# Two graph layers on eight cores: plain float32 for the first two tiles of h, the last y in halves, and the symmetric row tiles loaded from POOL's queue

## The chip, the cores and the metric

One Trainium2 chip; the kernel runs on all 8 NeuronCores, each with the same program and its own rotation of the feature columns. There is no traffic between cores. The metric is the device time of the slowest core in microseconds. Engines are called by their short names: PE (TensorE), DVE (VectorE), ACT (ScalarE), POOL (GpSimd), SP (SyncE).

## The reference, cut to what matters

```python
# x: [2048, 512], adj: [2048, 2048], all float32; weight [512, 512], bias [512]
def norm(x):                       # layer norm without scale, then relu
    m = mean(x, axis=-1); v = var(x, axis=-1)
    return maximum((x - m) / sqrt(v + 1e-5), 0)

h = norm(x)
x = x + adj @ (h @ weight) + bias                  # layer 1
g = norm(x)
s = (adj + adj.T) * 0.5 + eye
deg = sum(s, axis=1); dinv = where(deg > 0, deg ** -0.5, 0)
x = x + adj @ ((dinv[:, None] * s * dinv[None, :]) @ g)   # layer 2
```

## The kernel before, in words

**Layer 1** is computed on every core in full, as (adj @ h) @ weight with float32r matmuls. Each float32 operand is split into a high part (ACT copies it to float32r) and a low part (DVE subtracts the high part), and each product is three matmuls: high x high, high x low, low x high (`three`, L353 to L355). h has 16 tiles of 128 rows. The adjacency comes in 32 *groups* of 512 KB, one per *step* s = 8 b + g: b is one of 4 blocks of 512 output rows, g one of 8 pairs of h tiles. A step is 24 matmuls of 512 columns into four PSUM banks (`layer1`). `split_a(s)` on ACT and on DVE makes `a_hi`, `a_lo` of a group (two buffers; ACT waits until PE is done with step s - 2). After 8 steps, `split_t` on both engines splits the four columns c of the result, and `times_w(b)` multiplies by the weights, 48 matmuls, whose first four wait for `t_lo` of c = 0 to 3. `take_x1(t)` on DVE then adds the residual and takes the statistics of the next norm.

**The head.** x comes in nine pieces (`HEAD`: tiles 0, 1, then pairs), each followed by a piece of the adjacency on SP's queue. For a piece, DVE takes statistics (`bn_stats`, `end_stats`), ACT the root (`root_head`), DVE finishes 1/sqrt (`end_rstd`), ACT writes relu(x - mean) into `h_raw` (`center`) and then `h_hi`, DVE `h_lo` (`split_h`). From piece 3 on the statistics of the next piece stand between the dependent steps of `end_rstd`. Group 0 is loaded and split in halves; POOL does one of the subtractions (L340). 48 small matmuls (L414) keep PE busy before the first step.

**Layer 2** computes only the core's own 64 columns in plain float32. Each of 16 row tiles t of the symmetric matrix is built from two halves of adj and two of its transpose (`load_sum`, `load_tr`: 512 KB each): `add_sym(t)` on DVE adds them in place and sums the rows. The transpose has three buffers, `tr_raw`, so `load_tr` of half j waits for `sym_added` j - 2. `make_g` makes the own columns of g, `add_z_tile(t)` on PE adds g' s into z. z tiles are put between the steps of layer 1, in the order that PE's program gives. At the end z is copied by ACT, turned by PE (`turn_z`), scaled by DVE, and multiplied by the adjacency: y, 64 matmuls over the groups in the order `LAST`, the last ones b = 3. Each y block is copied (ACT), turned and folded (PE), added to x (DVE) and stored (SP).

**Queues.** All DMAs are issued by SP, in one order written by hand, in which a wait holds back what stands behind it. POOL adds the bias to x1's rows for b = 1 to 3, four tiles at a time (L347), once g of the block before is ready.

## Time and profile before

| | |
|---|---|
| runs of the kernel | 301.41 us median of 3 (301.13 to 302.19) |
| profiled execution | 301.66 us |
| its span, first to last instruction, slowest core (6) | 299.3 us (all cores 298.0 to 299.3) |
| TensorE busy | 288.4 us (96%) |
| VectorE busy | 175.8 us (59%) |
| ScalarE busy | 73.7 us (25%) |
| GpSimd busy | 26.0 us (9%) |
| DMA | 69.74 MB, 233 GB/s over the span, all from SP's queue |
| granted TensorE clock | 1.000 to 0.997 of full speed, by core |

A start and a duration in the timeline are in us from the first instruction. A matmul's recorded duration includes filling the array, so neighbours overlap and only the distance between starts tells the rate. PE busy means that some matmul is recorded as running.

### The profile page before, as it was taken

To read this page: it belongs to the slowest core of one execution; us is meant where nothing else is said; L and a number is where in the kernel's file an instruction comes from. 1 tells how busy PE (TensorE), PEld (TensorE's weight loads), DVE (VectorE), ACT (ScalarE), POOL (GpSimd) and SP (SyncE) were. 2 spreads that over 40 slices of the span, in tenths; PEclk is the share of its full clock that TensorE was granted. 3 is DMA by queue.
4 is the path that set the end of the run, shared out by engine and by line. 5 is a ranking of instruction groups with operands and counts; after the bars stand their busy time and mean duration, and the time that the engine had idled before them with its cause. 6 is when DMAs were issued, how large, how long until landed. Compare 5 with 4: busy or idle time off the path is not lost.

```text
span 299.0 us, 4343 instructions; the slowest of 8 cores (298.0 to 299.3 us)
## 1 busy us (share of the span) xinstructions
PE 288.4 (96%) x1408; PEld 210.5 (70%) x1408; DVE 175.8 (59%) x367; ACT 73.7 (25%) x111; POOL 26.0 (9%) x19
## 2 busy tenths in 40 slices
PE   7878999999999999999999999999999999999995
PEld 7756888778857858888758678888588887344442
DVE  2789997899578344878911636879614756310100
ACT  4568785500130112301112214011111120100100
POOL 0100000000036000003700000009000000000000
PEclk9999999999999999999999999999999999999999
DMA  5999799948951899991269998628999999991001
GB/s 121 340 305 280 227 310 315 301 161 262 331 194 57 241 306 330 349 271 54 70 221 302 286 253 290 196 45 226 248 313 342 354 350 318 301 336 52 20 18 35
DMA packets 22997, 69.74 MB, mean 233 GB/s; under 512 B 2240, under 2 KB 5312, under 8 KB 22976
## 3 DMA queue, kind: packets, MB, share of 16 engines
q1 hardware_dynamic: 22976, 69.48, 74.1%
q8 instruction: 11, 0.18, 0.2%
q14 instruction: 10, 0.08, 0.1%
HBM read 68.94 MB, written 0.52 MB: 232 GB/s over the span
## 4 chain that ended last, share of the span: by engine, by line
PE 70%; DMA 11%; DVE 9%; issue 6%; SPq 2%; ACT 2%; DVEq 0%; ACTq 0%
PE acc L353 17%; PE acc L354 16%; PE acc L355 16%; PE acc L405 10%; PE acc L461 9%; DMA a_raw<-adj_t 5%; DMA tr_raw<-adj_t_rows 3%; DMA xb<-x 2%; PE acc L436 1%; DVE a_lo L596 1%; DVE stats L600 1%; DVE sum_raw L731 1%; DVE h_lo L645 1%; DVE t_lo L689 1%; SPq L227 1%
## 5 line engine op out<-in xcount | busy, mean ns | idle before, releaser
L353 PE MATMUL acc<-a_hi,h_hi 128*128 128x512 f32 x256 | 100.6, 393 | 3.6 <-DVE h_lo L645 3.5
L354 PE MATMUL acc<-a_lo,h_hi 128*128 128x512 f32 x256 | 99.7, 389 | 0.0
L355 PE MATMUL acc<-a_hi,h_lo 128*128 128x512 f32 x256 | 99.6, 389 | 0.0
L353 PEld LDWEIGHTS acc<-a_hi,h_hi 128*128 128x128 f32 x256 | 48.0, 188 | 18.7 <-issue 8.9
L355 PEld LDWEIGHTS acc<-a_hi,h_lo 128*128 128x128 f32 x256 | 48.1, 188 | 10.2
L596 DVE TENSOR_TENSOR a_lo<-a_raw,a_hi 128x1024 fp32r<-128x1024 f32 x27 | 36.3, 1343 | 31.8 <-ACT a_hi L482 31.7
L354 PEld LDWEIGHTS acc<-a_lo,h_hi 128*128 128x128 f32 x256 | 48.1, 188 | 9.7
L482 ACT CAST a_hi<-a_raw 128x1024 fp32r<-128x1024 f32 x27 | 28.3, 1048 | 91.4 <-PE acc L355 86.7
L731 DVE SCALAR_TENSOR_TENSOR sum_raw<-sum_raw,tr_raw 128x1024 f32<-128x1024 f32 x27 | 37.6, 1413 | 10.7 <-DMA tr_raw<-adj_t_rows 9.4
L347 POOL TENSOR_TENSOR xb<-xb,bias_sb 128x512 f32<-128x512 f32 x12 | 23.9, 2023 | 176.1 <-DVE xb L766 176.1
L405 PE MATMUL acc<-sum_raw,xb 128*64 128x512 f32 x108 | 27.4, 597 | 0.5 <-DVE xb L766 0.5
L353 PE MATMUL acc<-w_hi,t_hi 128*128 128x512 f32 x64 | 25.2, 393 | 0.5 <-DVE t_lo L689 0.5
L355 PE MATMUL acc<-w_hi,t_lo 128*128 128x512 f32 x64 | 24.9, 389 | 0.0
L354 PE MATMUL acc<-w_lo,t_hi 128*128 128x512 f32 x64 | 24.9, 389 | 0.0
L461 PE MATMUL acc<-late,xb 128*64 128x512 f32 x104 | 23.5, 593 | 0.5 <-DVE xb L827 0.5
L405 PEld LDWEIGHTS acc<-sum_raw,xb 128*64 128x64 f32 x108 | 8.2, 136 | 15.7 <-issue 15.7
L834 DVE TENSOR_TENSOR late<-acc,xb 128x256 f32<-128x256 f32 x4 | 1.7, 424 | 26.8 <-PE acc L436 26.8
L461 PEld LDWEIGHTS acc<-late,xb 128*64 128x64 f32 x104 | 8.6, 137 | 12.6 <-issue 12.6
L353 PEld LDWEIGHTS acc<-w_hi,t_hi 128*128 128x128 f32 x64 | 12.0, 188 | 4.0 <-issue 1.7
L355 PEld LDWEIGHTS acc<-w_hi,t_lo 128*128 128x128 f32 x64 | 12.0, 188 | 2.5
L689 DVE TENSOR_TENSOR t_lo<-acc,t_hi 128x512 fp32r<-128x512 f32 x16 | 10.9, 688 | 4.9 <-ACT t_hi L505 4.9
L354 PEld LDWEIGHTS acc<-w_lo,t_hi 128*128 128x128 f32 x64 | 12.0, 188 | 2.4
(75 smaller groups left out, 195.0 us busy)
## 6 DMA issues: line engine op xcount, KB each, us to landing
tr_raw<-adj_t_rows SPq DMA_DIRECT2D x31, 512.0 KB, 9.6
a_raw<-adj_t SPq DMA_DIRECT2D x27, 512.0 KB, 7.1
sum_raw<-adj SPq DMA_DIRECT2D x27, 512.0 KB, 9.4
late<-adj_t SPq DMA_DIRECT2D x26, 512.0 KB, 13.7
xb<-x SPq DMA_DIRECT2D x7, 512.0 KB, 8.7
xb<-adj SPq DMA_DIRECT2D x5, 512.0 KB, 9.0
tr_raw<-adj_t SPq DMA_DIRECT2D x3, 512.0 KB, 9.6
sum_raw<-weight SPq DMA_DIRECT2D x4, 256.0 KB, 6.2
```

The source lines that it names most:

```text
L227: sp.dma_start(sum_half(t, h), sum_half(t, h, adj[t, h, :, :])).then_inc(sum_in[SYM_BUFS[t][h]], 16)
L347: nc.gpsimd.tensor_tensor(xb[:, t, :], xb[:, t, :], bias_sb[:, :], ALU.add)\
L353: nc.tensor.matmul(dst, wh, mh, start=first, stop=False)
L354: nc.tensor.matmul(dst, wh, ml, start=False, stop=False)
L355: return nc.tensor.matmul(dst, wl, mh, start=False, stop=last)
L405: ins = nc.tensor.matmul(dst, g_own[:, t, :], mov, start=t == 0, stop=t == NT - 1)
L436: ins = nc.tensor.matmul(acc[half:half + OWN, to, i * n:(i + 1) * n], of[:, i, half:half + OWN], by, start=True, stop=True)
L461: ins = nc.tensor.matmul(acc[OWN * k:OWN * (k + 1), Y_BANK[b], :], z_own[:, GK * g + k, :], view[:, k * BW:(k + 1) * BW], start=g == 0, st ...
L482: nc.scalar.copy(a_hi[:, s % 2, :], view).then_inc(a_hi_ready, 1)
L596: nc.vector.tensor_tensor(a_lo[:, s % 2, :], raw_slot(s)[0], a_hi[:, s % 2, :].bitcast(FP32), ALU.subtract).then_inc(a_lo_vec, 1)
L689: nc.vector.tensor_tensor(t_lo[:, c, :], acc[:, bank(b, c), :], t_hi[:, c, :].bitcast(FP32), ALU.subtract)\
L731: nc.vector.scalar_tensor_tensor(both, both, 1.0, sum_half(t, h, view), ALU.mult, ALU.add, accum_out=rowsum[:, t, h:h + 1])\
```

## The change: what it does

- Step 0 uses no splits: `h_plain` holds tiles 0 and 1 of h in float32 (in a buffer of `sum_raw` that is free then), and PE runs 8 plain float32 matmuls on it and the raw group 0 instead of 24 float32r ones. The splits of the two tiles, needed from step 8 on, are made after the head. POOL's and DVE's first half splits go.
- The small matmuls at the start are 32 instead of 48.
- In the head DVE's order for pieces 2 to 4 puts one statistic behind each `split_h`; from piece 5 they stand inside `end_rstd` as before. EPS is added inside `end_rstd`. ACT copies group 2 earlier. The weights are loaded one piece later.
- Behind step 7, ACT and DVE do `split_t` before `split_a(8)`, and the bias additions follow all four. `take_x1(0)`, `(1)` come ahead of `add_sym(1)`; `split_a(11)` ahead of `degrees(0)`.
- SP loads x, weights, all groups in order, and the late groups. POOL issues all loads of the symmetric tiles, and its bias additions stand among them.
- z tiles 0 and 1 follow step 11 instead of 10, tiles 2 and 3 step 14 instead of 13.
- `turn_z(0)` goes one z tile forward in PE's order, ahead of `add_z(14, 1)`.
- y of b = 3 is computed in two halves of 256 columns, each copied, turned, added and stored by itself.

```diff
 RAWS, TRS, SUMS = 3, 3, 9
-WARM_UP = 48
+WARM_UP = 32
...
+Y_PARTS = [(0, 0, BT), (1, 0, BT), (2, 0, BT), (3, 0, 2), (3, 2, BT)]
...
+    h_plain = sum_raw[:, 8, :].rearrange("p (t d) -> p t d", d=D)
...
+        def split_count(t):
+            return t - 1 if t >= 2 else NT - 1 + t
...
@@ -218,25 +224,8 @@
                 if s >= STEPS1 - 4:
                     sp.wait_ge(*step_done(STEPS1 - NG + (s - STEPS1 + 4) // 2))
                 elif s >= RAWS:
-                    sp.wait_ge(*low_done(s - RAWS))
-                    if s == RAWS:
-                        sp.wait_ge(a_lo_pool, 1)
+                    sp.wait_ge(*(step_done(0) if s == RAWS else (a_lo_ready, s - RAWS)))
                 sp.dma_start(view, adj_t[s // NG, s % NG, :, :]).then_inc(of, 16)
...
-                if i == 4:
+                if i == 5:
                     for c in range(ND):
                         sp.dma_start(w_raw[:, c, :], w_tiles[c, :, :]).then_inc(w_in, 16)
             sp.dma_start(bias_sb[:, :], bias.broadcast_to([P, D])).then_inc(bias_in, 16)
-            load_sym(0)
-            load_sum(1, 0)
-            load_tr(1, 0)
-            load_sum(1, 1)
-            for s in range(NG, NG + RAWS):
+            for s in range(NG, STEPS1):
                 load_group(s)
-            load_tr(1, 1)
...
+            def load_sum(t, h):
+                pool.dma_start(sum_half(t, h), sum_half(t, h, adj[t, h, :, :])).then_inc(sum_in[SYM_BUFS[t][h]], 16)
+            def load_tr(t, h):
+                j = half_index(t, h)
+                view, of, _ = tr_slot(j)
+                if TRS <= j < 2 * NT - 1:
+                    pool.wait_ge(sym_added, j - TRS + 1)
+                pool.dma_start(view, adj_t_rows[t, h, :, :]).then_inc(of, 16)
+            def load_sym(t):
+                for h in range(2):
+                    load_sum(t, h)
+                    load_tr(t, h)
+            def add_bias(b):
                 for t in range(BT * b, BT * (b + 1)):
                     nc.gpsimd.tensor_tensor(xb[:, t, :], xb[:, t, :], bias_sb[:, :], ALU.add)\
                       .then_inc(pool_biased, 1)
+            pool.wait_ge(x_in[-1], 16)
+            load_sym(0)
+            load_sum(1, 0)
+            load_tr(1, 0)
+            load_sum(1, 1)
+            pool.wait_ge(h_lo_ready, NT)
+            load_sum(2, 0)
+            load_tr(1, 1)
+            load_tr(2, 0)
+            load_sum(2, 1)
+            pool.wait_ge(w_lo_ready, ND)
+            load_sum(3, 0)
+            load_tr(2, 1)
+            load_tr(3, 0)
+            load_sum(3, 1)
+            load_tr(3, 1)
+            pool.wait_ge(stats_taken, BT)
+            load_sym(4)
+            pool.wait_ge(bias_in, 16)
+            for b in (1, 2):
+                t = BT * b
+                pool.wait_ge(z_added, t - 3)
+                load_sym(t + 1)
+                add_bias(b)
+                for u in (2, 3, 4):
+                    pool.wait_ge(z_added, t - 4 + u)
+                    load_sym(t + u)
+            pool.wait_ge(stats_taken, 3 * BT)
+            load_sym(14)
+            pool.wait_ge(z_added, 9)
+            load_sym(13)
+            add_bias(NB - 1)
+            pool.wait_ge(z_added, 10)
+            load_sym(15)
...
-                    pe.wait_ge(*low_done(s))
+                    pe.wait_ge(a_lo_ready, s)
                 def part(c, k):
                     t, m, n = GK * g + k, slice(c * P, (c + 1) * P), slice(k * BW, (k + 1) * BW)
-                    if s == 0 and c == 0:
-                        pe.wait_ge(*((a_lo_pool, 1) if k == 0 else low_done(0)))
-                    if b == 0 and c == 0:
-                        pe.wait_ge(h_lo_ready, t + 1)
+                    if s == 0:
+                        if c == 0:
+                            pe.wait_ge(first_in[k], 16)
+                            pe.wait_ge(plain_ready, k + 1)
+                        return nc.tensor.matmul(acc[:, bank(b, c), :], h_plain[:, k, m], a_raw[:, 0, n],
+                                                start=t == 0, stop=False)
+                    if c == 0 and (b == 0 or g == 0):
+                        pe.wait_ge(h_lo_ready, split_count(t))
                     if t == 0 and BT * b + c >= len(RING):
...
-                    if b > 0 and g == 2:
+                    if (b, g) in ((1, 3), (2, 2), (3, 2)):
                         add_z_tile(BT * b - 4)
                         add_z_tile(BT * b - 3)
-                    if 0 < b < NB - 1 and g == 5:
+                    if (b, g) in ((1, 6), (2, 5)):
                         add_z_tile(BT * b - 2)
                         add_z_tile(BT * b - 1)
                 times_w(b)
...
             ins.then_inc(z_bank_done, 1)
-            for t in range(NT - BT, NT - 1):
-                add_z(t, 1)
+            add_z(NT - 4, 1)
+            add_z(NT - 3, 1)
             turn_z(0)
+            add_z(NT - 2, 1)
             add_z(NT - 1, 1).then_inc(z_bank_done, 1)
-            for u, (b, g) in enumerate(LAST):
-                if u == 2:
-                    turn_z(1)
+            def last(u, cols, to):
...
+            whole, n = slice(0, BW), len(LAST) - NG
+            for u in range(n):
+                if u == 2:
+                    turn_z(1)
+                last(u, whole, Y_BANK[LAST[u][0]])
+                if LAST[u] == (1, NG - 1):
+                    turn_y(0)
+                if LAST[u] == (2, 2):
+                    turn_y(1)
+            for h in range(2):
+                if h:
+                    pe.wait_ge(y_copied, 1)
+                for g in range(NG):
+                    last(n + g, slice(h * BW // 2, (h + 1) * BW // 2), Y_BANK[h - 1])
+                    if g == 4 and h == 0:
+                        turn_y(2)
+                    if g == 4 and h == 1:
+                        pe.wait_ge(y_copied, NB)
+                        pe.wait_ge(z_ready, 2)
+                        turn(TURN_BANK[NB - 1], uppers[:, NB - 1, :, 0:P], fold, y_turned, (0, 1))
+            pe.wait_ge(y_copied, NB + 1)
+            pe.wait_ge(y_ready, 1)
+            turn(TURN_BANK[0], uppers[:, NB - 1, :, 0:P], fold, y_turned, (2, 3))
...
+            for t in range(2):
+                root_head(t)
+                center(t, t)
+                act.wait_ge(centered, t + 1)
+                act.wait_ge(rstd_ready, t + 1)
+                nc.scalar.activation(h_plain[:, t, :], h_raw[:, t, :], ACT.Copy, scale=rstd[:, t:t + 1])\
+                  .then_inc(plain_ready, 1)
             split_a(1)
             for i in range(2, len(HEAD)):
                 c0, c1 = HEAD[i]
                 root_head(i)
                 for t in range(c0, c1):
                     center(i, t)
-                if i > 2:
+                if i > 3:
                     split_a(i - 1)
                 for t in range(c0, c1):
                     split_h(i, t)
+                if i == 2:
+                    split_a(2)
                 if i >= len(HEAD) - ND:
                     split_w(i - len(HEAD) + ND)
+            for t in range(2):
+                act.wait_ge(plain_ready, t + 1)
+                nc.scalar.copy(h_hi[:, t, :], h_plain[:, t, :]).then_inc(h_hi_ready, 1)
...
             for b in range(1, NB):
                 n = NG * b
-                split_a(n)
+                if b > 1:
+                    split_a(n)
                 for c in range(ND):
                     split_t(b - 1, c)
+                if b == 1:
+                    split_a(n)
                 split_a(n + 1)
                 if b > 1:
                     root_deg(b - 1)
                     root_x1(b, BT * (b - 1), BT * b)
                 split_a(n + 2)
+                split_a(n + 3)
                 if b == 1:
                     root_deg(0)
                     root_x1(1, 0, BT)
-                for i in range(3, NG):
+                for i in range(4, NG):
                     split_a(n + i)
...
+            for i, (b, t0, t1) in enumerate(Y_PARTS):
+                act.wait_ge(y_done, i + 1)
+                nc.scalar.copy(uppers[:, b, t0:t1, 0:P],
+                               acc[:, Y_BANK[b if t0 == 0 else 0], t0 * P:t1 * P].rearrange("p (t m) -> p t m", m=P))\
                   .then_inc(y_copied, 1)
...
                 c0, c1 = HEAD[i]
-                v, r, a, m = rt[:, 0, c0:c1], rt[:, 2, c0:c1], rt[:, 3, c0:c1], rt[:, 4, c0:c1]
+                v, r, a, m = mv[:, c0:c1, 1], rt[:, 2, c0:c1], rt[:, 3, c0:c1], rt[:, 4, c0:c1]
...
-            split_h(0)
             dve.wait_ge(x_in[1], 16)
             end_stats(1, bn_stats(1))
             end_rstd(1)
             dve.wait_ge(x_in[2], 16)
             bn_stats(2)
-            first_half()
-            split_h(1)
             end_stats(2, bn_stats(3))
-            end_rstd(2)
-            split_a(1)
-            split_h(2)
-            dve.wait_ge(x_in[3], 16)
-            bn_stats(4)
-            split_h(3)
-            end_stats(3, bn_stats(5))
-            for i in range(3, len(HEAD)):
+            for i in (2, 3, 4):
+                c0 = HEAD[i][0]
+                end_rstd(i)
+                split_a(i - 1)
+                split_h(c0)
+                dve.wait_ge(x_in[i + 1], 16)
+                bn_stats(c0 + 2)
+                split_h(c0 + 1)
+                end_stats(i + 1, bn_stats(c0 + 3))
+            for i in range(5, len(HEAD)):
                 c0, c1 = HEAD[i]
                 after = HEAD[i + 1] if i + 1 < len(HEAD) else None
                 bn = end_rstd(i, after)
@@ -683,17 +691,15 @@
                     split_h(t)
                 if i >= len(HEAD) - ND:
                     split_w(i - len(HEAD) + ND)
+            for t in range(2):
+                dve.wait_ge(h_hi_ready, split_count(t))
+                nc.vector.tensor_tensor(h_lo[:, t, :], h_plain[:, t, :], h_hi[:, t, :].bitcast(FP32),
+                                        ALU.subtract).then_inc(h_lo_ready, 1)
...
             add_sym(0)
             for b in range(1, NB):
                 n, t = NG * b, BT * b
-                split_a(n)
-                split_t_add_bias(b - 1)
-                split_a(n + 1)
+                if b > 1:
+                    split_a(n)
+                for c in range(ND):
+                    split_t(b - 1, c)
                 if b == 1:
+                    for r in range(BT):
+                        biased[r] = noted(nc.vector.tensor_tensor(xb[:, r, :], xb[:, r, :], bias_sb[:, :], ALU.add))
+                    split_a(n)
+                    take_x1(0)
+                    split_a(n + 1)
+                    take_x1(1)
                     add_sym(1)
-                    take_x1(0)
-                    take_x1(1)
                     add_sym(2)
                     take_x1(2)
                     aggregated = take_x1(3)
                     split_a(n + 2)
                     add_sym(3)
+                    split_a(n + 3)
                     degrees(0)
                     make_g(1, 0, BT, aggregated)
                     noted(nc.vector.tensor_tensor(fold, identity[:, 0:OWN], identity[:, OWN:P], ALU.add))
                 else:
+                    split_a(n + 1)
                     add_sym(t - 1)
                     degrees(b - 1)
                     for r in range(BT):
@@ -795,7 +808,7 @@
                     make_g(b, t - BT, t, aggregated)
                     split_a(n + 2)
                     add_sym(t)
-                split_a(n + 3)
+                    split_a(n + 3)
...
+            for i, (b, t0, t1) in enumerate(Y_PARTS):
+                y = acc[:, TURN_BANK[b if t0 == 0 else 0], t0 * OWN:t1 * OWN].rearrange("p (t n) -> p t n", n=OWN)
+                dve.wait_ge(y_turned, i + 1)
+                nc.vector.tensor_tensor(result[:, b, t0:t1, :], y, own_x[:, BT * b + t0:BT * b + t1, :], ALU.add)\
                   .then_inc(y_ready, 1)
```

## Rows read from the trace of the kernel before

**Rows 1.** The page, section 1: busy us of TensorE, its share of the span, instructions

```profile
PE 288.4 (96%) x1408; PEld 210.5 (70%) x1408; DVE 175.8 (59%) x367; ACT 73.7 (25%) x111; POOL 26.0 (9%) x19
```

**Rows 2.** Timeline of PE, head: start us, duration us, instruction, [idle before, releaser]

```profile
1.90 8.49 PE L414 MATMUL acc<-identity 128*64 128x64 f32 x96 [1.90 <-POOL identity L335]
10.32 0.50 PE L353 MATMUL acc<-a_hi,h_hi 128*128 128x512 f32 x1
...
17.28 0.47 PE L353 MATMUL acc<-a_hi,h_hi 128*128 128x512 f32 x1 [1.21 <-DVE h_lo L645]
...
24.19 0.47 PE L353 MATMUL acc<-a_hi,h_hi 128*128 128x512 f32 x1 [1.20 <-DVE h_lo L645]
```

**Rows 3.** Timeline of DVE, head

```profile
10.54 0.70 DVE L600 BATCH_NORM_STATS2 stats<-xb 128x6 f32<-128x512 f32 x1 [0.18 <-DMA xb<-x]
...
16.39 0.74 DVE L645 SCALAR_TENSOR_TENSOR h_lo<-sum_raw,rstd,h_hi 128x512 fp32r<-128x512 f32 x1
...
19.10 0.25 DVE L606 BATCH_NORM_AGGREGATE mv<-stats 128x2 f32<-128x6 f32 x2
...
19.84 0.17 DVE L629 RECIPROCAL rt<-rt 128x2 f32<-128x2 f32 x1
...
21.47 0.16 DVE L640 SCALAR_TENSOR_TENSOR rstd<-rt 128x2 f32<-128x2 f32 x1
...
22.15 1.23 DVE L596 TENSOR_TENSOR a_lo<-a_raw,a_hi 128x1024 fp32r<-128x1024 f32 x1
23.30 1.41 DVE L645 SCALAR_TENSOR_TENSOR h_lo<-sum_raw,rstd,h_hi 128x512 fp32r<-128x512 f32 x2
```

**Rows 4.** Timeline of ACT, head

```profile
6.33 0.72 ACT L494 ACTIVATE h_hi<-sum_raw,rstd 128x512 fp32r<-128x512 f32 x1 [0.47 <-DVE rstd L640]
...
19.44 0.30 ACT L523 ACTIVATE rt<-mv,eps 128x2 f32<-128x2 f32 x1 [2.71 <-DVE mv L606]
19.77 1.34 ACT L488 ACTIVATE sum_raw<-xb,neg_mean 128x512 f32<-128x512 f32 x2
21.02 1.03 ACT L482 CAST a_hi<-a_raw 128x1024 fp32r<-128x1024 f32 x1
```

**Rows 5.** Timeline of PE, end of step 7 and first product with W

```profile
56.69 0.39 PE L355 MATMUL acc<-a_hi,h_lo 128*128 128x512 f32 x1
...
61.39 0.47 PE L353 MATMUL acc<-w_hi,t_hi 128*128 128x512 f32 x1 [0.27 <-DVE t_lo L689]
```

**Rows 6.** Timeline of ACT, the same stretch

```profile
54.66 1.05 ACT L482 CAST a_hi<-a_raw 128x1024 fp32r<-128x1024 f32 x1 [5.57 <-DMA a_raw<-adj_t]
```

**Rows 7.** Timeline of PE, the first z tile

```profile
87.30 1.08 PE L405 MATMUL acc<-sum_raw,xb 128*64 128x512 f32 x4 [0.49 <-DVE xb L766]
```

**Rows 8.** Timeline of DVE, after the first product: `split_a(8)`, sym 1's second half, x1

```profile
61.76 1.22 DVE L596 TENSOR_TENSOR a_lo<-a_raw,a_hi 128x1024 fp32r<-128x1024 f32 x1
...
64.50 1.22 DVE L731 SCALAR_TENSOR_TENSOR sum_raw<-sum_raw,tr_raw 128x1024 f32<-128x1024 f32 x1
...
65.64 0.69 DVE L704 TENSOR_TENSOR xb<-acc,xb 128x512 f32<-128x512 f32 x1
...
67.40 0.69 DVE L704 TENSOR_TENSOR xb<-acc,xb 128x512 f32<-128x512 f32 x1
```

**Rows 9.** All transfers into `tr_raw` (x31): us from issue to landing

```profile
DMA to landing us min/median/max: 3.7/9.1/14.0
```

**Rows 10.** Timeline of POOL, the bias additions of b = 3

```profile
201.92 8.04 POOL L347 TENSOR_TENSOR xb<-xb,bias_sb 128x512 f32<-128x512 f32 x4 [53.65 <-DVE xb L766]
```

**Rows 11.** Timeline of DVE, beside them

```profile
204.27 2.31 DVE L731 SCALAR_TENSOR_TENSOR sum_raw<-sum_raw,tr_raw 128x1024 f32<-128x1024 f32 x1
```

**Rows 12.** Timeline of all engines: start and end of the last product

```profile
264.98 1.94 PE L461 MATMUL acc<-late,xb 128*64 128x512 f32 x8 [0.31 <-DVE xb L827]
...
295.03 0.58 ACT L579 COPY xb<-acc 128x512 f32<-128x512 f32 x1 [6.75 <-PE acc L461]
296.02 0.69 PE L436 MATMUL acc<-xb 128*64 128x64 f32 x16 [1.08 <-ACT xb L579]
```

149 lines of the change are left out of this document (28 added, 121 removed).

## The prediction

> **What bounds the kernel.** The page first: TensorE (PE) is busy for 96% of the span [rows 1], so only its idle stretches and its own work can shorten the run. Then PE's timeline, for starts that come later than the usual step of 0.227 us from one 512-column float32r matmul to the next. A step of layer 1 has 24 of them, 5.44 us; a product with W has 48, 10.9 us. The gaps are few. PE starts at 10.32 and stands still before steps 1 and 2, each time for a low half of h from VectorE (DVE) [rows 2]. In the first product with W its matmul of c = 3 was due 10 x 0.227 us after the last one of step 7 (56.69), at 58.96, and came at 61.39: 2.43 us lost [rows 5]. The timeline of ScalarE (ACT) says why: `split_a(8)` stands ahead of `split_t(0, c)`, and its group landed late, an idle of 5.57 us [rows 6]; on DVE, every `t_lo` alternates with a bias addition. There is 0.5 us before the first z tiles [rows 7], 0.3 to 0.5 before the last product, and a tail behind the last matmul: copy, turn, add, store [rows 12]. Elsewhere PE is dense. The sum runs over those places.
>
> **The head (steps 0 to 4).** Step 0 no longer needs splits of h or A. `h_plain(0)` is the activation that ran from 6.33 to 7.05 [rows 4]; the warm-up ends later. Its 48 matmuls took 8.49 us, 0.177 each [rows 2], so 32 from 1.90 end at 7.6. Full-width plain float32 is in no row. The nearest is 8 records of 64-column-wide float32 matmuls in 1.94 us [rows 12]: a matmul is two records, two halves of the array run side by side, so one takes about 0.87 us net of the last one's tail. If width costs nothing, eight take 7.0 us, against 5.44 for the 24 that they replace; if full width cost both halves, 14. Below 5.44 nothing in the rows points. I take 7.2, at the near end, as four streams of 0.227 give it too. Step 0 then runs from 7.6 to 14.9.
>
> What follows is not PE's to decide. DVE still cannot begin tile 2 before its x lands, at 10.5 [rows 3]. From there I chained start-to-start cadences: statistics to aggregation 0.79 (the 0.70 of one and a tenth for the wait), aggregation to reciprocal 0.74, from there to rstd's start 1.63 with two statistics between and 0.8 bare (my reading of three dependent steps), `split_a` to `split_h` 1.15 [rows 3]; on ACT, aggregation to root 0.34, root to centers 0.33, two centers 1.25, an A copy 1.05 [rows 3, 4]; and PE starts 0.89 after the `split_h` that it waits for began (16.39, 17.28) [rows 2, 3].
> - Tile 2: two splits are gone from between the statistics (1.2 us). `split_h(2)` starts at 15.0, step 1 at 15.9 (17.28 before).
> - Tile 4: aggregation 17.7, rstd 19.25, `split_a(2)` 19.35, `split_h(4)` 20.5; step 2 at 21.4, without a stall (24.19 before).
> - Tile 6: aggregation 23.2, ACT's root and centers to 25.1, and only then its copy of group 3, to 26.2. DVE waits for that; `split_h(6)` 27.35, step 3 at 28.25, while PE was free at 26.9.
> - Tile 8: here DVE does the statistics of tiles 8 to 11. It paid for that transition before step 2; now it pays before step 4. Aggregation 30.1, `split_a(4)` 33.1, `split_h(8)` 34.25, step 4 at 35.15. Before it was 24.19 + 2 x 5.44 = 35.07.
>
> From there DVE's period, about 5.25 us by the same cadences with a weight split, is under PE's 5.44. Of 2.7 us of earlier start nothing is left: +0.1, and 1 us either way for cadences that I cannot see. Plain float32 has 1.0 us of cover before step 1. The copies and splits of tiles 0 and 1 (1.2 us on ACT, 1.3 on DVE) fall between 50 and 52, beside PE's step 7; uncovered they would cost 1.3. W's loads, moved behind group 4, land near 26 and are used from 35; without that cover each us late is a us.
>
> **The first product with W.** ACT takes each `split_t` as its column ends, and the biases stand behind all four `t_lo`. DVE finishes `add_sym(0)` near 54.7; `t_lo(3)` runs from 58.0 to 58.7, PE wants it at 59.0. So -2.4. The other bound is -1.4, if tile 0's symmetric halves, issued by POOL once the last x has landed (about 33), come over 1 us after the 51.8 at which DVE asks for them.
>
> **What is late next.** DVE's order becomes four biases, `split_a(8)`, x1(0), `split_a(9)`, x1(1), sym 1, sym 2, x1(2), x1(3), `split_a(10)`. A bias takes 0.6, half a split; a split with a diagonal and one symmetric half 2.74, another half 1.14, an x1 1.76 [rows 8]. From 58.65 that makes 58.65 + 2.4 + 2.74 + 2 x 1.76 + 1.15 = 68.45 for the end of sym 1's first half. This releases `load_tr(2, 1)`, now in POOL's queue; it lands L later, and `split_a(10)` is done at 68.45 + L + 1.15 + 3.5 + 1.15 = 74.25 + L. PE wants step 10 at 56.9 + 10.9 + 10.9 = 78.7. Every us of L over 4.5 is a us of PE. On SP the shortest landing was 3.7, the median 9.1, the longest 14.0 [rows 9]. At 68.4 the POOL queue is empty and SP has one or two groups under way, so the short end is near. No row has a transfer issued by POOL; I add 1.4 for it, L = 5.1, +0.7. Bounds: 0 (3.7) and +4.6 (9.1). Behind a waiting POOL stand only its own loads and bias additions, 8.0 us for four [rows 10]: tile 6's halves come behind those of b = 1 (near 112, needed by 115.7), tile 15's behind those of b = 3 (232 to 234, needed by 235). Groups on SP pass all that, but after 57 PE never stood for one.
>
> Rows speak of one more contact: beside POOL's additions a symmetric half on DVE takes 2.3 us instead of 1.14 [rows 8, 10, 11]. The Trainium skill, SBUF — State Buffer, section "Who interferes with whom", calls the port pair of the two an exclusive lock, and says that a DMA issued from GpSimd can wait on it for its descriptors while VectorE runs in a two-port mode; by that rule it would be a reason against this move. DVE's long instructions in the stretch at 68 are not of the kinds that it lists, so the sum would be the same.
>
> **The z tiles.** Tiles 0 and 1 move from behind step 10 to behind step 11. `make_g` ends near 87.3 and PE comes at 89.8: the idle 0.49 goes [rows 7]. -0.5 (bounds 0, -0.5).
>
> **Before the last product.** `turn_z(0)` goes ahead of one z tile (0.87 us), so DVE's scaling is done when PE arrives: -0.4 (bounds 0, -0.5) [rows 12].
>
> **Last y in halves.** The matmuls stream half the columns in twice the number. 16 records of 64 columns took 0.69 us with their tail [rows 12], so issue does not bind at 256: 0 (bound +0.5). Behind the last one copy, turn, add and store handle half as much: 0.58 becomes 0.36, 0.69 becomes 0.47, and 0.25 for the other two: -0.7 (bounds -0.3, -0.9).
>
> **Sum.** +0.1 - 2.4 + 0.7 - 0.5 - 0.4 - 0.7 = -3.2 us. The profiled run took 301.66 us around a span of 299.3; that becomes 298.5 around 296.1. It lies 0.25 above the median of the runs, 301.41, so I predict 298.2 us.
>
> **Rivals.**
> 1. POOL's loads are slow (the other side). The place is step 10. The rest of the sum is -3.9; at L = 8.4 it is eaten, from L = 9.3 the kernel is slower by over 0.3%; at L = 10.5 it takes 303.5 us. For it: SP's median of 9.1. Against it: those stood behind others in one queue, here none stands ahead. Slower 0.12; within 0.3% 0.08; still faster but over 299.9 us 0.06.
> 2. The head keeps its early start, because DVE's chain of tiles 6 and 8 is shorter than mine. If step 3 follows step 2 without a stall (26.9) and step 4 loses 1.3, the time is 296.8 us, and at best 295.5. For it: DVE's wait for ACT at tile 6 is a meeting of two chains, each good to a few tenths. 0.12.
> 3. The queues change nothing (L = 3.7) and only the orders count: 297.5 us. It is counted in my forecast.
>
> **Numbers.** The forecast (296.9 to 299.9) has 0.62, rival 1 0.26, rival 2 0.12. A measurement of this kernel tells 0.3%, 0.9 us, from no change. Faster: 0.62 + 0.12 + 0.06 = 0.80; same 0.08; slower 0.12. The range 296.2 to 301.0 leaves out the slower cases and the far end of rival 2.
>
> **What would show it.** PE's first layer-1 matmul near 7.6, step 1 at 15.9, step 2 at 21.4, stalls of 1.4 us before steps 3 and 4, step 4 near 35.1. No stall in the first product with W. DVE waits at sym 2's second half for `tr_raw`, to about 73.5, and PE stands 0 to 1.5 us near 78.7. No idle before the first z tiles. From the last matmul of layer 2 to the end 3.7 us instead of 4.4. I am wrong if a full-width float32 matmul takes over 1 us, if step 4 starts over 1 us off 35.1, or if POOL's loads land over 6 us after their release.

## The result and the profile after

The changed kernel takes 304.19 us (median of 18 runs, 302.36 to 307.75), the kernel before 302.16 us on the same chip. The ratio is **1.0048, with a 95% interval of 1.0025 to 1.0071**: slower by 0.5%, where 298.2 us and a gain of 1.1% were forecast. (Runs that a disturbance of a whole die had hit are left out of every ratio and range of spans.)

The spans of the profiled run come first, core by core.

```profile
core 0: 304.4 us, clock 0.994
core 1: 296.7 us, clock 1.000
core 2: 296.5 us, clock 1.000
core 3: 299.6 us, clock 0.999
core 4: 296.9 us, clock 1.000
core 5: 301.7 us, clock 1.000
core 6: 300.8 us, clock 1.000
core 7: 295.7 us, clock 1.000
```

Four cores have about the span that was forecast (295.7 to 296.9 against 296.1), four are 3.5 to 8.3 us over it, and the longest is the time. The other runs look alike: of 128 core spans 41% are under 298 us, and the slowest core of a run is at 302.3 in the median. So the page of the changed kernel, which is that of core 0, has to be read against a core without stalls. The page, section 1 [rows 1]:

```profile
PE 288.7 (95%) x1400; PEld 210.1 (69%) x1400; DVE 165.3 (54%) x358; ACT 73.4 (24%) x112; POOL 53.2 (17%) x82
```

**The head**, PE's timeline of core 0 [rows 2]. Step 0 takes 7.1 us, then PE stands before steps 1, 3 and 4:

```profile
1.91 5.58 PE L403 MATMUL acc<-identity 128*64 128x64 f32 x64 [1.91 <-POOL identity L275]
7.42 7.13 PE L353 MATMUL acc<-a_raw,sum_raw 128*128 128x512 f32 x16
16.48 0.47 PE L338 MATMUL acc<-a_hi,h_hi 128*128 128x512 f32 x1 [1.93 <-DVE h_lo L654]
...
28.91 0.47 PE L338 MATMUL acc<-a_hi,h_hi 128*128 128x512 f32 x1 [1.16 <-DVE h_lo L654]
...
35.81 0.47 PE L338 MATMUL acc<-a_hi,h_hi 128*128 128x512 f32 x1 [1.22 <-DVE h_lo L654]
```

**The first product with W** has no gap [rows 5]; on DVE the last `t_lo` waits for ACT alone and the bias additions follow it [rows 8]:

```profile
58.61 0.69 DVE L701 TENSOR_TENSOR t_lo<-acc,t_hi 128x512 fp32r<-128x512 f32 x1 [0.67 <-ACT t_hi L517]
59.21 2.49 DVE L787 TENSOR_TENSOR xb<-xb,bias_sb 128x512 f32<-128x512 f32 x4
61.62 1.22 DVE L612 TENSOR_TENSOR a_lo<-a_raw,a_hi 128x1024 fp32r<-128x1024 f32 x1
```

**Step 10.** POOL's issue of `load_tr(2, 1)`, then DVE's wait for it, then PE's step 10 and step 12 (timelines of POOL, DVE and PE, core 0):

```profile
69.52 0.53 POOL L286 DMA_DIRECT2D tr_raw<-adj_t_rows  x1 [11.89 <-DVE sum_raw L737]
```

```profile
67.73 1.23 DVE L737 SCALAR_TENSOR_TENSOR sum_raw<-sum_raw,tr_raw 128x1024 f32<-128x1024 f32 x1 [0.17 <-DVE sum_raw L726]
...
74.99 1.23 DVE L737 SCALAR_TENSOR_TENSOR sum_raw<-sum_raw,tr_raw 128x1024 f32<-128x1024 f32 x1 [3.27 <-DMA tr_raw<-adj_t_rows]
...
94.82 1.23 DVE L737 SCALAR_TENSOR_TENSOR xb<-xb,tr_raw 128x1024 f32<-128x1024 f32 x1 [3.81 <-DMA tr_raw<-adj_t_rows]
```

```profile
80.96 0.47 PE L338 MATMUL acc<-a_hi,h_hi 128*128 128x512 f32 x1 [1.38 <-DVE a_lo L612]
...
97.34 0.47 PE L338 MATMUL acc<-a_hi,h_hi 128*128 128x512 f32 x1 [1.63 <-DVE a_lo L612]
```

The buffer is released when the addition that begins at 67.73 ends (68.96), the new half is there at 74.99: 6.0 us, of which 0.56 pass before POOL's issue. Over the eight cores it is 5.4 to 6.3, and PE stands 0.8 to 1.8 us before step 10.

**Step 28.** POOL's four bias additions, DVE's splits of steps 28 and 29, and PE's step 28, all of core 5. A split alone takes 1.23; of the 7.74 us of the two, the first takes 6.6 and ends 1.1 after POOL's last addition. In order: DVE, POOL, PE.

```profile
217.25 7.74 DVE L612 TENSOR_TENSOR a_lo<-late,a_hi 128x1024 fp32r<-128x1024 f32 x2
```

```profile
217.75 5.01 POOL L295 TENSOR_TENSOR xb<-xb,bias_sb 128x512 f32<-128x512 f32 x4
```

```profile
224.00 0.47 PE L338 MATMUL acc<-a_hi,h_hi 128*128 128x512 f32 x1 [1.54 <-DVE a_lo L612]
```

**The last product with W.** On core 0 POOL adds biases from 216.90 to 223.1 and only then issues tile 15's halves. SP has put late groups ahead meanwhile. In order: POOL; the transfers of the stretch 214 to 245 (count, size, median us from issue to landing); DVE; PE.

```profile
216.90 6.23 POOL L295 TENSOR_TENSOR xb<-xb,bias_sb 128x512 f32<-128x512 f32 x4
223.08 0.57 POOL L279 DMA_DIRECT2D sum_raw<-adj  x1
```

```profile
late<-adj_t SPq DMA_DIRECT2D x6, 512.0 KB, 9.7
sum_raw<-adj POOLq DMA_DIRECT2D x3, 512.0 KB, 10.6
tr_raw<-adj_t_rows POOLq DMA_DIRECT2D x3, 512.0 KB, 12.9
tr_raw<-adj_t SPq DMA_DIRECT2D x3, 512.0 KB, 6.5
xb<-adj POOLq DMA_DIRECT2D x1, 512.0 KB, 15.7
late<-adj_t_rows POOLq DMA_DIRECT2D x1, 512.0 KB, 17.4
```

```profile
239.96 0.29 DVE L726 SCALAR_TENSOR_TENSOR xb<-identity,xb 128x128 f32<-128x128 f32 x1 [5.00 <-DMA xb<-adj]
...
242.45 1.23 DVE L737 SCALAR_TENSOR_TENSOR xb<-xb,late 128x1024 f32<-128x1024 f32 x1 [1.05 <-DMA late<-adj_t_rows]
```

```profile
246.73 0.47 PE L338 MATMUL acc<-w_hi,t_hi 128*128 128x512 f32 x1 [3.36 <-DVE t_lo L701]
...
248.41 0.63 PE L338 MATMUL acc<-w_hi,t_hi 128*128 128x512 f32 x1
248.84 0.63 PE L339 MATMUL acc<-w_lo,t_hi 128*128 128x512 f32 x1
```

After 3.36 us without a matmul the product begins at full clock; 1.2 us later the granted clock falls to 0.50 (1.2 GHz) for 3.4 us, with starts 0.43 us apart: another 1.8 us.

**The tail** [rows 12]: copy 0.37, turn 0.45, addition 0.29.

```profile
300.97 0.37 ACT L594 COPY xb<-acc 128x256 f32<-128x256 f32 x1 [3.31 <-PE acc L450]
301.59 0.45 PE L425 MATMUL acc<-xb 128*64 128x64 f32 x8 [0.71 <-ACT xb L594]
```

Between PE's milestones the stretches read as follows, in us (ranges over the eight cores; "clean" is what PE needs without any stall; a value can be off by 0.1):

| stretch | clean | before | changed | changed, core 0 |
|---|---|---|---|---|
| start of the 1st product | | 57.1 to 58.2 | 56.5 to 58.2 | 57.7 |
| 1st product | 10.6 | 11.9 to 12.4 | 10.6 to 10.7 | 10.6 |
| its end to the 2nd product | 51.4 | 51.3 to 52.1 | 52.4 to 55.3 | 54.7 |
| end of 2nd to 3rd | 51.4 | 51.3 to 51.4 | 51.3 to 51.7 | 51.4 |
| end of 3rd to 4th | 47.6 | 47.5 to 47.6 | 47.5 to 51.0 | 51.0 |
| 4th product | 10.6 | 10.6 to 10.7 | 10.6 to 12.4 | 12.4 |
| end of 4th to first matmul of the last product | | 12.0 to 12.2 | 11.5 | 11.5 |

Against the forecast core 0 starts the first product 0.8 us late, loses 2.6 us more than forecast in the next stretch, 3.4 before the fourth product and 1.8 in it: 8.6 us on 296.1. Its span is 304.4, so 0.3 comes back elsewhere.

### The profile page after: what moved, and what is told of

Same layout as the page of the kernel before. It is cut to its first block, busy times and chain, and to the rows that moved or that the text cites. A ratio compares the mean times of both kernels' runs of the same rounds, so it can differ in the third digit from the quotient of the medians.

```text
span 304.4 us, 4341 instructions; the slowest of 8 cores (295.7 to 304.4 us)
## 1 busy us (share of the span) xinstructions
PE 288.7 (95%) x1400; PEld 210.1 (69%) x1400; DVE 165.3 (54%) x358; ACT 73.4 (24%) x112; POOL 53.2 (17%) x82
## 3 DMA queue, kind: packets, MB, share of 16 engines
q0 software_dynamic: 9216, 33.56, 35.3%
## 4 chain that ended last, share of the span: by engine, by line
PE 64%; DMA 14%; DVE 10%; issue 6%; POOL 2%; ACT 2%; SPq 1%; POOLq 0%; DVEq 0%; ACTq 0%
PE acc L338 16%; PE acc L340 15%; PE acc L339 15%; PE acc L450 9%; PE acc L394 8%; DMA late<-adj_t_rows 6%; DMA tr_raw<-adj_t_rows 6%; DMA xb<-x 3%; DVE stats L616 2%; DVE a_lo L612 1%; POOL xb L295 1%; PE acc L425 1%; DVE h_lo L654 1%; DVE stats L713 1%; DVE xb L710 1%
## 5 line engine op out<-in xcount | busy, mean ns | idle before, releaser
L338 PE MATMUL acc<-a_hi,h_hi 128*128 128x512 f32 x248 | 97.4, 393 | 7.3 <-DVE h_lo L654 4.3
L339 PE MATMUL acc<-a_lo,h_hi 128*128 128x512 f32 x248 | 96.6, 389 | 0.0
L340 PE MATMUL acc<-a_hi,h_lo 128*128 128x512 f32 x248 | 96.5, 389 | 0.0
L612 DVE TENSOR_TENSOR a_lo<-a_raw,a_hi 128x1024 fp32r<-128x1024 f32 x27 | 34.1, 1265 | 34.7 <-ACT a_hi L494 34.6
L737 DVE SCALAR_TENSOR_TENSOR sum_raw<-sum_raw,tr_raw 128x1024 f32<-128x1024 f32 x27 | 32.4, 1222 | 11.7 <-DMA tr_raw<-adj_t_rows 10.4
L279 POOL DMA_DIRECT2D sum_raw<-adj x27 | 14.5, 539 | 109.4 <-PE acc L394 54.5
L286 POOL DMA_DIRECT2D tr_raw<-adj_t_rows x31 | 16.4, 530 | 52.1 <-DVE sum_raw L737 51.8
L450 PE MATMUL acc<-late,xb 128*64 128x512 f32 (+1 forms) x124 | 24.1, 524 | 0.0
L295 POOL TENSOR_TENSOR xb<-xb,bias_sb 128x512 f32<-128x512 f32 x12 | 17.7, 1506 | 0.0
L338 PEld LDWEIGHTS acc<-w_hi,t_hi 128*128 128x128 f32 x64 | 12.4, 194 | 6.4 <-issue 3.8
L848 DVE TENSOR_TENSOR late<-acc,xb 128x256 f32<-128x256 f32 (+1 forms) x5 | 1.9, 371 | 26.3 <-PE acc L425 26.3
L339 PEld LDWEIGHTS acc<-w_lo,t_hi 128*128 128x128 f32 x64 | 12.4, 195 | 2.6
```

Of the source, the lines that this page charges most:

```text
L279: pool.dma_start(sum_half(t, h), sum_half(t, h, adj[t, h, :, :])).then_inc(sum_in[SYM_BUFS[t][h]], 16)
L286: pool.dma_start(view, adj_t_rows[t, h, :, :]).then_inc(of, 16)
L295: nc.gpsimd.tensor_tensor(xb[:, t, :], xb[:, t, :], bias_sb[:, :], ALU.add)\
L338: nc.tensor.matmul(dst, wh, mh, start=first, stop=False)
L339: nc.tensor.matmul(dst, wh, ml, start=False, stop=False)
L340: return nc.tensor.matmul(dst, wl, mh, start=False, stop=last)
```

## The experiments

Sixteen kernels, each timed against the kernel before in the same set of runs (its median was 302.2 to 303.6 us by set). A product is one of the four with W; "1-2" and "3-4" are the stretches from the end of the first to the second and from the end of the third to the fourth (clean: 51.4 and 47.6), over the cores of the profiled run.

| kernel | ratio to before, interval | 1-2 | 3-4 |
|---|---|---|---|
| changed kernel | 1.0048 (1.0025 to 1.0071) | 52.4 to 55.3 | 47.5 to 51.0 |
| e1_all_on_sp | 1.010 (1.007 to 1.013) | 55.5 to 58.8 | 47.6 |
| e2_before_pool_queue | 1.0048 (1.0022 to 1.0075) | 51.4 | 47.6 to 53.3 |
| e3_bias_behind_15 | 1.0015 (0.999 to 1.0039) | 52.6 to 55.8 | 47.5 to 49.5 |
| e4_late_groups_held | 1.0015 (0.9981 to 1.0048) | 52.5 to 55.4 | 47.6 to 49.3 |
| e5_old_order_b1 | 1.0059 (1.0032 to 1.0086) | 51.4 to 56.1 | 47.5 to 49.4 |
| e6_sym1_first | 0.9987 (0.996 to 1.0014) | 51.3 to 51.8 | 47.5 to 49.9 |
| e7_old_order_bias_hold | 0.9998 (0.9963 to 1.0032) | 51.3 to 56.9 | 47.5 to 47.6 |
| e8_before_tail_only | 0.9972 (0.9945 to 0.9999) | | |
| e9_sym1_bias_hold | 0.9852 (0.9812 to 0.9891) | 51.3 to 53.2 | 47.5 to 48.6 |
| e10_all_four | 0.9857 (0.9822 to 0.9893) | 51.3 to 51.4 | 47.5 to 47.7 |
| e11_before_head_only | 1.0068 (1.0037 to 1.0098) | 51.3 to 52.8 | 47.5 to 47.6 |
| e12_dve_order_only | 0.9936 (0.9898 to 0.9974) | 51.3 to 51.8 | 48.1 to 50.3 |
| e13_bias_after_split | 0.9854 (0.9831 to 0.9878) | 51.4 to 52.3 | 47.5 to 47.6 |
| e14_bias_twice | 0.9852 (0.9824 to 0.9879) | 51.4 to 53.2 | 47.5 to 47.6 |
| e15_bias_by_dve | 0.9841 (0.9817 to 0.9864) | 51.3 to 51.9 | 47.5 to 47.6 |
| e16_after_bias_dve | 1.004 (1.0015 to 1.0064) | 52.5 to 55.2 | 47.5 to 50.3 |

### Queue or order?

**e1**: the changed kernel with all loads on SP again, in the order of before.

```diff
 # SP, behind the bias load
-for s in range(NG, STEPS1): load_group(s)
+load_sym(0); load_sum(1, 0); ...        # SP's list of the kernel before
 # POOL: only the bias additions of b = 1 to 3
```

> The whole change but for the queues: the symmetric halves go back to SP's queue, in the order of the kernel before, the bias additions back to their old waits on POOL. Theory Q (the two queues are the cause: tile 15's halves share the DMA engines with the late groups, land behind 240 on the slow cores and stop the product with W of b = 3): no core is left near 300, all spans 295 to 297, step 10 late by at most 1 us, ratio to the kernel before 0.985 to 0.99. Rival R (something else of the change, a matmul order or the clock behind idle stretches, makes the slow cores): some cores stay at 300 and more and the ratio stays above 1.00.

It was the slowest of all, which is what rival R expects. But the last stage is clean on every core, as theory Q expects, and the time is lost in 1-2. The order of DVE and ACT that comes with the change asks for halves that one queue, filled in the order of before, has not brought: on core 7 DVE waits 2.6 us for a transpose half, to 87.0, and PE stands 3.94 at 89.5; on core 5 it is 3.36.

**e2**: the kernel before with the new queues alone.

```diff
-load_sym(...) and load_group(...) interleaved on SP
+for s in range(NG, STEPS1): load_group(s)       # SP; load_sym on POOL, bias additions at their new places in its list
```

> The kernel before with nothing changed but the queues: symmetric halves and bias additions in POOL's order, groups in SP's. Theory Q: PE is 3 us later at b = 3 than in the changed kernel, and so is every release, so the same wait appears before the last product with W on some cores; ratio 1.005 to 1.02. Rival R (it takes the earlier PE of the changed kernel, or another part): ratio 0.995 to 1.003.

The first product takes 10.6 on all cores: the queues alone remove the gap that the prediction put down to the order. The stretch 1-2 is clean and 3-4 is not. But only core 0 waits for tile 15, as theory Q says (2.87 before the fourth product); cores 3, 4, 6 and 7 stand at step 28. On core 6 a symmetric half takes DVE 6.17 us instead of 1.22, exactly beside POOL's additions, and PE stands 2.68 and then runs at half clock to 226.4:

```profile
212.83 6.17 DVE L717 SCALAR_TENSOR_TENSOR xb<-xb,tr_raw 128x1024 f32<-128x1024 f32 x1 [1.50 <-DMA tr_raw<-adj_t_rows]
```

```profile
212.91 5.00 POOL L296 TENSOR_TENSOR xb<-xb,bias_sb 128x512 f32<-128x512 f32 x4
```

**e3, e4**: the two halves of a cure for tile 15.

```diff
 # e3, POOL
-add_bias(NB - 1)
 pool.wait_ge(z_added, 10)
 load_sym(15)
+add_bias(NB - 1)
 # e4, SP
+sp.wait_ge(tr_last_in, 16)
 load_late(0)
```

> The changed kernel with POOL's four bias additions of b = 3 moved behind the loads of tile 15, which are so issued 5 to 6 us earlier (near 217.5 instead of 223). If the lateness comes from POOL's own work in front of the loads: the wait before the last product with W is gone on all cores, ratio to before about 0.99. If it comes from sharing the engines with SP's groups: tile 15 lands 3 to 5 us earlier, the worst wait (3.4 us) falls to under 1 us, but step 10 and steps 13 and 26 keep theirs, and the ratio is 0.993 to 1.0.

> The changed kernel with SP's first late group held until the last half of tile 15 has landed. Nothing else is then under way beside tiles 13 and 15. Theory Q: the last half lands near 231 instead of 235 to 242, no core waits before the product with W of b = 3, ratio 0.99 to 0.997. If the late groups run short for the last product in turn, PE shows idle after 262. If a transfer issued by POOL is slow by itself: it lands at 235 or later still, and the ratio stays at 1.005.

Each takes 0.3% of the loss away, less than was expected, and both leave the stretch 1-2 as it is. With the biases behind tile 15 one core still waits 1.73 before the fourth product. With the late groups held, none does; two cores lose 1.54 us at step 28.

**e5**: the order of before on ACT, DVE and for the z tiles, new queues.

```diff
-if b > 1: split_a(n)
-for c in range(ND): split_t(b - 1, c)
+split_a(n)
+split_t_add_bias(b - 1)      # as before, z tiles too
```

> The changed kernel with the order of the kernel before behind step 7 (split_a(8) first, biases between the t_lo, sym 1 ahead of x1(0), z tiles behind steps 10 and 13); POOL's queue, head and tail stay changed. Theory O (the new order of DVE is what costs PE 1 to 4 us between the first two products with W): the stretch from the end of the first to the start of the second is 51.4 us on all cores, as in the kernel before with POOL's queue, and the first product itself stays without stalls, since its group lands in time by the queues alone; the waits at b = 3 stay. Ratio to before 0.998 to 1.004. Rival P (POOL's loads are late whatever the order): the stretch stays at 52.4 to 55.3 us.

Neither theory holds on all cores: 1-2 is clean on five. The first product is back at 12.0 (each `t_lo` alternates with a bias), and on cores 0, 2 and 4 PE stands 1.5 to 2.7 at step 12, near 98. On core 0 that is POOL's additions again, at 91.22, with a symmetric half of 5.88 us beside them.

**e6**: one line of the changed kernel moved.

```diff
 split_a(n)
+add_sym(1)
 take_x1(0)
 split_a(n + 1)
 take_x1(1)
-add_sym(1)
 add_sym(2)
```

> The changed kernel with one line moved: add_sym(1) right behind split_a(8), ahead of take_x1(0). Its first half is then added 4.6 us earlier, and so is the release of load_tr(2, 1). If the transfer's landing after that release is what holds step 10 (its time L over 4.5 us): with 4.6 us given back, step 10 starts without a stall on all cores and the stretch between the products falls by 1 to 2 us. Rival: DVE's own work in front of split_a(10) fills the time; then step 10 stays late by the same 0.8 to 1.8 us. The waits at b = 3 stay, ratio 1.00 to 1.003.

POOL issues `load_tr(2, 1)` 4.0 us earlier (65.48 instead of 69.52) and no core stands at step 10. DVE's rows, core 0: the half that was awaited to 74.99 is not awaited at all.

```profile
72.12 1.22 DVE L737 SCALAR_TENSOR_TENSOR sum_raw<-sum_raw,tr_raw 128x1024 f32<-128x1024 f32 x1
...
73.27 0.69 DVE L710 TENSOR_TENSOR xb<-acc,xb 128x512 f32<-128x512 f32 x1
```

The half lands less early than it is issued: the way from release to landing is 6.3 to 8.0 us here. The sequels go too (step 12, step 13), but for 0.4 us on one core: 1-2 is 51.3 to 51.8 on all cores. The time follows only by 0.6%, since some core still waits in 3-4.

**e7, e8**: old order with both cures of the last stage; and the kernel before with only turn_z forward and the last y in halves.

```diff
 # e7 = e5 + the lines of e3 and e4
 # e8, on the kernel before: Y_PARTS, last(u, cols, to), turn(..., blocks), turn_z(0) one z tile earlier
```

> e5 with both cures for b = 3: the four bias additions behind tile 15's loads, and the first late group held until tile 15 has landed. If the two causes add up, no core waits before the last product with W, and only step 28 can be late by up to 2 us on some cores: spans 294.5 to 297.5, ratio 0.983 to 0.992. If not, spans near 300 remain and the ratio is over 0.995.

> The kernel before with turn_z(0) forward and the last y in halves alone. By my terms -0.4 and -0.7 us: from the end of the last product with W to the last product 11.6 us instead of 12.0, and 0.6 us less behind PE's last instruction, so a ratio of 0.9955 to 0.9975. Rival: halves cost issue time on PE, ratio 1.00.

In e7 the last stage is clean on all eight cores; the time is lost in the first product (12.0 to 13.1) and on two cores at step 12. e8 gives 0.28%, 0.8 us (interval 0 to 1.7), of the 1.1 that the prediction had for the two items. Its trace also shows how uneven the kernel before is: in front of and in the first product, which e8 leaves alone, the loss goes from 0.0 to 2.5 us by core, and core 1 waits 3.12 before its first z tiles.

### Are the cures enough together?

**e9** = the line of e6 with those of e3 and e4. **e10** adds one exchange, **e12** is e10 without e3 and e4.

```diff
 # e10, e12
-if b == NB - 1: add_sym(14)
 split_a(n + 4)
+if b == NB - 1: add_sym(14)
```

> The changed kernel with three moves together: add_sym(1) ahead of take_x1(0), the bias of the last stage behind tile 15's loads on POOL, and SyncE's late groups held until tile 15's last half has landed. Theory L+R (the loss is waits of the b loops for halves that land late, at step 10 and at the last product, each on some cores, and the slowest core sets the time): first to second product 51.3 to 51.8 us on every core, no wait before the last product; what may stay is 1.5 us at step 28, where the split of that group stands behind the addition of tile 14. Slowest core about 298, ratio 0.985 to 0.993. Rival N (cores wait on DMA wherever the order has least slack, whatever is moved; the queues' sharing is the loss): the waits turn up at another step, ratio 0.997 to 1.005 as in the parts alone.

> The same, and DVE's split of step 28 ahead of the addition of tile 14 (two lines exchanged). Theory L+R: last two stretches 51.4 and 47.6 us on all cores, the span 295 to 297 on all eight, ratio 0.980 to 0.988, which is the time forecast for the change. Rival N: one stretch is still 1.5 us or more longer on a core or two, ratio above 0.99.

> The changed kernel with its queues as they are and only the two moves on DVE: add_sym(1) ahead of take_x1(0), the split of step 28 ahead of the addition of tile 14. If the queue cures are needed too (theory L+R): the first two stretches 51.3 to 51.8 and 51.4, the last 47.6 on most cores and 48 to 51 on one or two that wait before the last product; ratio 0.99 to 1.0, above that of all four moves by 0.5% or more. If the order on DVE is all (rival D): the same ratio as with all four moves, within 0.3%.

e9 is faster than before by 1.5%, 4.5 us, with two statements moved and one wait added to the changed kernel. That ratio is better than the 1.1% forecast for the change, but the time, 298.98, is not below the 298.2 forecast: the kernel before took 303.5 in this set. Its longest and its shortest span:

```profile
core 0: 297.7 us, clock 1.000
...
core 5: 295.3 us, clock 0.999
```

Of its 48 core spans 96% are under 298, where before has 30 to 50%, depending on the set. Core 0, the longest, still loses 1.5 us before the second product, behind transpose halves that DVE waits for to 118.3. The parts were worth 0.3%, 0.3% and 0.6%, the three together 2.0%. With intervals of 0.2 to 0.4 points on each ratio the surplus is not far beyond the noise; the traces show what would give it: each part alone takes a wait from some cores, and the slowest of eight is still one that has another. e10 is no faster than e9. e12 lacks the queue cures and is 0.8% above e10; all its cores wait before the fourth product, three of them over 2 us.

**e11**: the kernel before with the new head alone.

> The kernel before with only the head of the changed one: plain float32 for tiles 0 and 1 in step 0, their split at the end of the head, 32 warm-up matmuls, the waits of step 3 by step 0. Queue, order behind the head and tail as before. Prediction's head term (+0.1): first matmul 7.4 to 8.3 instead of 9.8 to 10.3, but the first product starts at 57 to 58 as before, ratio 0.998 to 1.002. Rival 2 (the early start is kept): the first product starts at 55 to 56, ratio 0.993 to 0.995.

```diff
-for k: first_half(k) on ACT, DVE, POOL; 24 float32r matmuls
+h_plain(t) = relu(x - mean) * rstd; 8 float32 matmuls on a_raw    # order and queues as before
```

Both theories missed: 0.7% slower. The first matmul comes at 7.7 to 8.5 as expected, and PE stands up to 4.92 us before the first product with W. On that core (2) ACT waits 8.24 us for group 8 [rows 6]:

```profile
59.56 1.04 ACT L485 CAST a_hi<-a_raw 128x1024 fp32r<-128x1024 f32 x1 [8.24 <-DMA a_raw<-adj_t]
```

With SP's one queue, the stalls before steps 3 and 4 hold back the group load that waits for those splits (34.98 instead of 32.76 on core 6 of before) and everything queued behind it, symmetric halves and group 8. With the new queues or `split_t` ahead of `split_a(8)` nothing stands behind that.

### Late transfers, or POOL in VectorE's way?

What was left in 3-4 I had first read as tile 14 landing late. The rows of e2 above say otherwise, and four more kernels test it.

```diff
 # e13, POOL, on e9
+pool.wait_ge(a_lo_ready, STEPS1 - 3)
 add_bias(NB - 1)
 # e14, POOL, on e9: the four additions twice, a wait between the two sets
 # e15 on e9, e16 on the changed kernel: POOL's additions of b = 3 gone, on DVE
 split_a(n + 4)
+if b == NB - 1: xb[:, t, :] += bias_sb for t in 12 to 15
 split_a(n + 5)
```

> The kernel with three moves (e9_sym1_bias_hold) and one more wait: POOL begins the bias additions of the last stage only once VectorE has split the group of step 29. Theory P (while POOL's additions run back to back, a VectorE instruction with both inputs in SBUF is shut out until they end; there it took 4.81 us instead of 1.23): no split of step 28 or 29 over 1.3 us, third to last product 47.5 to 47.6 us on all cores, ratio within 0.3% of e9 or up to 0.3% lower. Theory Q' (what was left at steps 28 and 29 is late landings): the same stalls of 0.2 to 0.8 us on one or two cores as in e9.

> e9_sym1_bias_hold with each of the four bias additions of the last stage done twice, so eight in a row on POOL, 10 us instead of 5 (the output of tiles 12 to 15 then holds the bias once too often). Theory P: VectorE's split of step 29, ready at 219 to 222, is shut out until the eight end near 227.8 and takes 7 to 10 us; TensorE stands 3 to 5 us before step 29 on most cores, ratio 1.0% to 1.7% above e9. Theory Q': VectorE and POOL share without loss, the split takes at most 2.5 us and nothing is late; ratio within 0.3% of e9.

> e9_sym1_bias_hold with the four bias additions of the last stage done by VectorE, between the splits of steps 28 and 29, 2.4 us where it waits 2.5 to 5 us for ScalarE anyway. Theory P: all of the last stage clean on all cores as in e13, ratio equal to e13's within 0.3%. Rival: VectorE has no room, its additions push the split of step 29 past its time; stalls of up to 1 us there, ratio up to 0.3% above e9.

> The changed kernel with the same additions on VectorE and nothing else moved; POOL's loads then stand as in e3_bias_behind_15, and the difference of the two is POOL's additions alone. Theory P: no stall of 1.54 us at step 28 on any core; step 10 and its sequels stay (first to second product 52.4 to 55.6), third to last product 47.5 to 49; ratio 0.995 to 1.001, below e3's 1.0015. Theory Q': the stall of 1.54 us at step 28 is there on one to three cores as before, ratio as e3.

In e9 the split of step 29 on core 7, with POOL's additions from 217.58 to 222.61, and the stall that follows:

```profile
218.90 4.81 DVE L613 TENSOR_TENSOR a_lo<-late,a_hi 128x1024 fp32r<-128x1024 f32 x1 [2.55 <-ACT a_hi L495]
```

```profile
223.85 0.47 PE L339 MATMUL acc<-a_hi,h_hi 128*128 128x512 f32 x1 [0.76 <-DVE a_lo L613]
```

In e13 and e15 no split of step 28 or 29 takes over 1.23 and 3-4 is clean on all cores; e15 has the lowest ratio of all, though its interval covers e9's. Core 5 of e15:

```profile
213.75 2.49 DVE L819 TENSOR_TENSOR xb<-xb,bias_sb 128x512 f32<-128x512 f32 x4
219.06 1.23 DVE L612 TENSOR_TENSOR a_lo<-late,a_hi 128x1024 fp32r<-128x1024 f32 x1 [2.81 <-ACT a_hi L494]
```

e14 missed what I expected of it. The first four additions shut the split of step 29 out to their end, as in e9 (core 0: they end at 222.66, and the split, begun at 221.24, takes 2.52). But my wait between the sets let DVE in; from there the two took turns, and no split came late:

```profile
221.24 2.52 DVE L617 TENSOR_TENSOR a_lo<-late,a_hi 128x1024 fp32r<-128x1024 f32 x1 [5.02 <-ACT a_hi L499]
226.67 1.82 DVE L617 TENSOR_TENSOR a_lo<-late,a_hi 128x1024 fp32r<-128x1024 f32 x1 [2.92 <-ACT a_hi L499]
```

So eight in one run without a gap remain untried. e16 missed its ratio too: it is no better than the changed kernel and not below e3: the stall at step 28 is gone on all cores, yet 1-2 is untouched and four cores still wait for tile 15, among six late groups. The additions explain step 28, not the loss as a whole.

## Why the prediction was wrong, point by point

- **The head: right.** Step 0 took 7.1 us (forecast 7.2). Steps 1, 3 and 4 of core 0 came at 16.5, 28.9 and 35.8 (15.9, 28.25, 35.15), with stalls of 1.2 us before steps 3 and 4 (1.4). Each comes 0.6 to 0.7 late, and on core 6 step 4 comes at 36.3. Of the early start nothing was left, as forecast; rival 2 is out. That the head alone, in the old queue, costs 0.7% (e11) the prediction did not see: it counted the head's stalls for PE, not for SP's queue.
- **The first product: the size right on the core that was read, the cause half wrong.** Before it, and in it, the kernel before lost 2.5 us on core 6 and 1.3 to 2.5 on the others; the changed one loses nothing. Order was the reason given; e2 has the old order and no loss too, since group 8 comes earlier from a queue without symmetric halves. Only beside the new head does the order count: there DVE makes two late splits of h (1.28 us) first, `t_lo` starts at 56.64 on core 0 of e5 instead of 54.44 in e2, and the alternation costs its gaps (12.0).
- **Step 10: the term was mis-sized.** It forecast a release-to-landing L of 5.1 and +0.7. L was 6.0 on core 0 (5.4 to 6.3 over the cores), PE came 1.6 late. The prediction stopped there. The delay moves DVE's later additions and so the release of tile 4's last transpose half, awaited for 3.81 us; step 12 is late by 1.63, and on cores 3, 5 and 6 step 12 by 1.0 and step 13 by another half us, where POOL's biases hold up one split for 6.3 us. The stretch lost 1.0 to 3.9 us, not 0.7. e6 shows that one line carries all of it.
- **What stands behind POOL's additions: this step cost the slowest core most, 5.2 of its 8.6 us, and the forecast had nothing for it.** Its "tile 15's behind those of b = 3 (232 to 234, needed by 235)" held on core 7 (225.9 to 235.3), not on core 0 (234.0 to 242.3). No late group is counted beside these landings. "Groups on SP pass all that, but after 57 PE never stood for one" asked only whether PE waits for the groups, not what they do to the halves: three pairs of late groups issued at 221.7, 227.1 and 232.6 shared the transfer engines with tile 15, whose last half took 17.4 us. In the queue of before they stood behind it; there tile 15, issued at 216.0 to 217.7, had landed by 231.5 on core 6. e3 and e4 each cut the loss; in e4 and e9 no core waits before the fourth product.
- **POOL and VectorE: seen and dismissed.** The rows cited had 2.3 us instead of 1.14 [rows 10, 11]. The prediction asked only whether the contact could delay a DMA. The Trainium skill, SBUF — State Buffer, section "Who interferes with whom", also says that a VectorE instruction with two SBUF inputs contends with a GpSimd one that reads SBUF, and, of the shared port pair, that whoever issues first holds it for the whole instruction while the other is fully blocked. On the contact the traces agree (4.81 and 6.17 us for instructions of 1.23). On who is blocked, and for how long, they differ: the block lasts over four instructions of POOL, and on core 5 here and core 6 of e2 it is VectorE's instruction that the record starts first, by 0.50 and 0.08 us.
- **z tiles, turn_z, the last y: right.** Nothing stands before the first z tiles; from the fourth product to the last one 11.5 instead of 12.0 to 12.2; from the last matmul of layer 2 to the end of the span 3.5 to 3.8 instead of 4.2 to 4.6. The last two give 0.8 us in e8, 0.3 less than forecast and within its interval.
- **The sum.** On the four cores that wait at step 10 alone (0.8 to 1.1 us) it came true: 295.7 to 296.9 against 296.1. It was a sum for one core. The page and the terms described a profile in which all eight cores were within 1.3 us, and a range of 296.2 to 301.0 had no case in which single cores fall behind. That profile was an even one of an uneven kernel: in the runs of the kernel before beside the experiments, its core spans go from 295.7 to 304.5, 5.2 us from the shortest to the longest in a median run. Rival 1 came nearest: slower, by loads from POOL. But it put the price on a slow landing at step 10 (L of 9.3), and L was 6, so that it came near is luck.

## What to carry to other kernels

Splitting one DMA queue in two gives up its order: before, list for each load what the other queue may now put beside it, and give the awaited one priority by holding the rest with a wait. When the time is that of the slowest of eight cores, read the spans of all of them over several runs before adding up a sum for one; a slack of a microsecond in a landing can be a loss on some core, and a cure that does little alone is not refuted by that. Elementwise work on POOL is not free because it is off the path: look at the length of VectorE's instructions beside it.
